# Summing the products of three batches at a time, mostly, in place of two, in a bilinear pair layer on eight cores

## The chip, the cores and the metric

The kernel runs on 8 cores of one Trainium2 chip. Each core has 256 of the 2,048 samples and does the whole computation for them; nothing passes between cores. The metric is the device time in microseconds of the slowest core, as a median of runs. All arithmetic of the layers is in fp32.

## What is computed

The reference looks up 40 embeddings of 64 numbers for each sample, forms for each of the 780 pairs of fields (i, j) the bilinear value p W q with a 64x64 matrix of that pair, and puts the 780 values and 16 dense ones through a small network:

```python
    e = jnp.stack([tbl_0[ids[:, 0]], tbl_1[ids[:, 1]], ...], axis=1)      # (2048, 40, 64)
    p = inputs[:, rowidx]
    q = inputs[:, colidx]
    out = jnp.einsum('bie,fie,bif->bi', p, param, q)                      # 780 pairs
    h = jnp.concatenate([z, dense_ctx], axis=1)
    h = jnp.maximum(h @ W_top1 + b_top1, 0.0)
    h = jnp.maximum(h @ W_top2 + b_top2, 0.0)
    y = h @ W_top3
```

## The kernel before

**Embeddings.** Two fields make a couple, so there are 20. Four couples have tables of 1,000 rows, and their embeddings are made on TensorE by one-hot matrices (`turn_couple`, L441). The other 16 are gathered by GpSimd, four indirect DMAs per couple (L278), with a dummy addition between any two (L287, tile `space`) that spaces them. GpSimd runs up to five couples ahead of TensorE (L274). A gathered couple lies in `stage`; TensorE turns it with two transposes (L455, tile `turn`), ScalarE copies the result to `pT` (L326). Here the gathered couples are numbered 0 to 15, in the order in which they are turned.

**Bilinear products.** The pairs are cut into units, 2 units make a half and 2 halves a batch: 100 halves, 50 batches. `bilinear(h)` (L459) issues four matmuls for half h (L479), with 64 rows each, whose sums stand in T, in PSUM. T has three slots (`T_SLOTS`), so half h waits until VectorE has read half h - 3 (L465). VectorE multiplies each half of T with the other embedding of the pair (L421) into `prod`, which has room for four batches (`PROD_RING`, L420).

**Sums.** What is left is a sum over 64 rows for every pair. `reduce(b)` (L483) does it on TensorE: four matmuls with 32 columns each (L493) for the four units of batch b, accumulated in `z` over 16 batches. There are three such groups of 16 (48 batches); the last two batches are summed at the end (L500). After each group ScalarE copies z away (L334), and the next group's first sum waits for that (L488). The network (L518, L558, L564) follows at the end.

**The order on TensorE** is written out in L540 to L545: half after half, behind each half the sums that `reduced_after(h)` names, and then the turns of `TURN_AFTER`, a table that follows from which half needs which couple first. Before the change, `reduced_after` names two batches behind every fourth half (L236):

```python
            b = h // 2
            return [b - 2, b - 1] if h % 2 and b % 2 == 0 and b else []
```

So TensorE alternates between four halves (two batches) of bilinear products and the sums of the two batches before the last one. ScalarE goes through the same list to place its copies of z.

**Parameters.** SP loads two batches of matrices at a time, 512 KB (L255), into a ring of ten, and issues the load for batch b when 2(b - 5) halves are done (L253). The load that is issued after 22 halves is the one for batches 16 and 17.

In the profile every fp32 matmul stands as two instructions. So a half is x8 there, a batch of sums x8, and a turn, x2, one each for its two transposes.

Of the kernel before, what the change touches and what calls it, by code (L numbers as in the profile page):

```python
# [21 lines left out]
SLOTS = 16  # L22
# [53 lines left out]
FULL_GROUPS = NU // UNITS_PER_GROUP  # L76
GROUPS = FULL_GROUPS + 1
W1_BLOCKS = 2 * FULL_GROUPS + 1
CTX_ROW = 2 * 2 * (BATCHES - FULL_GROUPS * SLOTS)


def units_of(h):
# [12 lines left out]
def build(B, CTX, table_rows, H1, H2):  # L95
# [27 lines left out]
    with ctx:  # L123
# [107 lines left out]

        def reduced_after(h):


            b = h // 2
            return [b - 2, b - 1] if h % 2 and b % 2 == 0 and b else []  # L236

        @block.sync
        def _(sp):
# [51 lines left out]
        def _(act):  # L291
# [64 lines left out]
            for h in range(-1, HALVES):  # L356
                for b in reduced_after(h):
                    if (b + 1) % SLOTS == 0:
                        take_z(b // SLOTS)
                for F in TURN_AFTER.get(h, ()):  # L360
                    if F not in LOOKED_COUPLES:
                        take_couple(F)
# [63 lines left out]
        def _(pe):  # L426
# [113 lines left out]
            for h in range(HALVES):  # L540
                bilinear(h)
                for b in reduced_after(h):
                    reduce(b)
                for F in TURN_AFTER.get(h, ()):
                    turn_couple(F)  # L545
# [93 lines left out]
```

How the kernel before makes its waits and increments, by code:

```python
        @block.sync  # L238
# [4 lines left out]
                    table = tables[LOOKED[k]].rearrange("(p t) e -> p (t e)", t=SLICES)  # L243
                    for rows in (slice(0, SPREAD_ROWS), slice(SPREAD_ROWS, SLICE_ROWS)):
                        sp.dma_start(looked_tables[rows, k, :, :].rearrange("p t e -> p (t e)"),
                                     table[rows]).then_inc(tables_loaded[n], 16)
            for b in range(BATCHES):
                n, rest = divmod(b, BATCHES_PER_LOAD)
                if not rest:
                    assert LOADED_AHEAD + BATCHES_PER_LOAD <= W_RING
                    if b >= EAGER_LOADS:
                        sp.wait_ge(T_ready, max(2 * (b - LOADED_AHEAD), b - EAGER_LOADS + 1))
                    at = b % W_RING
                    sp.dma_start(w[:, at:at + BATCHES_PER_LOAD, :].rearrange("p b c -> p (b c)"),
                                 param_in[n]).then_inc(w_loaded[at // BATCHES_PER_LOAD], 16)
                k = b - TOWER_AT
                if 0 <= k < W1_BLOCKS:
                    sp.dma_start(w1[:, k, :], w1_in[k]).then_inc(w1_loaded[k], 16)
                if k == W1_BLOCKS:
                    sp.dma_start(w2[:, :, :], w2_in).then_inc(tower_loaded, 16)
                    sp.dma_start(small[:, :], small_in).then_inc(tower_loaded, 16)
            sp.wait_ge(y_ready, 1)
            sp.dma_start(out, y_sb[:, :]).then_inc(y_stored, 16)
            sp.wait_ge(y_stored, 16)
```

## Time and profile before

| | us |
|---|---|
| median of 3 runs | 193.54 (193.26 to 193.6) |
| the profiled execution: its time | 193.47 |
| the profiled execution: span of its slowest core, 3 | 191.9 |
| spans of the eight cores | 190.7 to 191.9 |
| busy on core 3: TensorE (PE) | 185.3 |
| VectorE (DVE) | 130.8 |
| GpSimd (POOL) | 94.9 |
| ScalarE (ACT) | 27.2 |

The time is 1.6 us over the span of the slowest core: what lies before its first and behind its last instruction. A busy TensorE is not one at its peak: in the profile, matmuls are pipelined, and short waits between them do not show as idle time. They show in the weight loads (PEld), whose groups are broken where a matmul had to wait, and in the chain of waits, where a stretch of matmuls takes longer than its count.

### The profile page before, as it was taken

Reading aid. Unit: us, or ns where it says so; the run is one execution under the profiler, and the core shown is the slowest. Engines: PE = TensorE matmul, PEld = TensorE weight load, DVE = VectorE, ACT = ScalarE, POOL = GpSimd, SP = SyncE. Lnnn points to the kernel's source line nnn. Section 1 sums busy time; section 2 is a strip of 40 time slices with the busy share of each in tenths; the row PEclk is TensorE's granted clock in tenths of the full one; section 3 lists DMA queues with packets and bytes.
Section 4 is the critical chain, followed back from the end, with each engine's and each line's share of the span. In section 5 each row is a group of like instructions: output and inputs, shape, how many; then the busy total and the mean of one; then the engine's idle time right before and its main releaser. Section 6 shows DMA issues by size and latency. Waiting matters only on the chain.

```text
span 191.9 us, 3962 instructions; the slowest of 8 cores (190.7 to 191.9 us)
## 1 busy us (share of the span) xinstructions
PE 185.3 (97%) x1470; PEld 115.9 (60%) x1470; DVE 130.8 (68%) x129; ACT 27.2 (14%) x56; POOL 94.9 (49%) x130
## 2 busy tenths in 40 slices
PE   6998999999997999999999999999999999999995
PEld 5466775566544655466555576555666555587682
DVE  2599286976677677977779877779877779850000
ACT  4869410000000001000000000100001000010032
POOL 2888888998888888988888800000000000000000
PEclk9999999999999999999999999999999999999999
DMA  5894156224441454668543223332033300000000
GB/s 79 234 285 153 21 162 204 66 87 133 130 119 35 130 180 138 187 230 268 160 132 86 75 103 113 109 108 77 37 111 113 109 0 3 0 0 3 0 0 0
DMA packets 8654, 20.05 MB, mean 105 GB/s; under 512 B 2239, under 2 KB 2384, under 8 KB 8636
## 3 DMA queue, kind: packets, MB, share of 16 engines
q1 hardware_dynamic: 6274, 17.56, 28.4%
q0 software_dynamic: 2048, 2.10, 6.0%
q8 instruction: 12, 0.20, 0.5%
q10 hardware_dynamic: 314, 0.14, 0.3%
q14 instruction: 6, 0.05, 0.1%
HBM read 19.80 MB, written 0.00 MB: 103 GB/s over the span
## 4 chain that ended last, share of the span: by engine, by line
PE 67%; POOL 24%; DMA 4%; issue 3%; ACT 0%; POOLq 0%; ACTq 0%
PE T L479 37%; PE z L493 18%; POOL stage L278 16%; POOL space L287 8%; PE T L518 7%; DMA stage<-tbl,idx 3%; PE turn L455 2%; PE T L558 2%; PE z L500 1%; DMA idx<-ids 1%; PE T L564 1%; PE z L505 0%; ACT h L372 0%; POOLq L286 0%; ACT y_sb L375 0%
## 5 line engine op out<-in xcount | busy, mean ns | idle before, releaser
L421 DVE TENSOR_TENSOR prod<-T,pT 128x1024 f32<-128x1024 f32 x100 | 115.9, 1218 | 35.5 <-PE T L479 29.7
L479 PE MATMUL T<-pT,w 64*128 64x256 f32 x800 | 97.5, 388 | 0.0
L479 PEld LDWEIGHTS T<-pT,w 64*128 64x128 f32 x800 | 74.2, 186 | 27.9 <-issue 21.8
L278 POOL DMA_INDIRECT stage<-tbl,idx x64 | 61.8, 965 | 12.9 <-POOL space L287 9.2
L493 PE MATMUL z<-prod,consts_sb 128*32 128x512 f32 x384 | 46.2, 598 | 0.0
L287 POOL TENSOR_TENSOR space<-space 128x200 f32<-128x200 f32 x61 | 32.7, 536 | 1.1
L493 PEld LDWEIGHTS z<-prod,consts_sb 128*32 128x32 f32 x384 | 10.0, 109 | 22.3 <-issue 22.3
L326 ACT COPY pT<-turn 128x256 f32<-128x256 f32 x16 | 6.0, 372 | 101.0 <-PE turn L455 83.1
L441 PE MATMUL T<-onehot,looked_tables 125*64 125x256 f32 x128 | 15.0, 382 | 1.4 <-ACT onehot L317 0.7
L389 DVE TENSOR_SCALAR onehot<-ids_everywhere,row_of_sb 125x512 f32<-125x512 f32 x24 | 13.5, 637 | 2.2 <-issue 2.2
L441 PEld LDWEIGHTS T<-onehot,looked_tables 125*64 125x64 f32 x128 | 10.4, 136 | 5.9 <-issue 3.6
L518 PE MATMUL T<-zs,w_sb 128*128 128x256 f32 x56 | 12.6, 383 | 0.0
L518 PEld LDWEIGHTS T<-zs,w_sb 128*128 128x128 f32 x56 | 10.5, 190 | 2.1 <-issue 0.7
L334 ACT COPY zs<-z 128x512 f32<-128x512 f32 (+1 forms) x4 | 2.1, 532 | 46.9 <-PE z L493 35.9
L455 PEld LDWEIGHTS turn<-consts_sb,stage 128*128 128x128 f32 x32 | 3.2, 140 | 9.0 <-issue 9.0
L455 PE MATMUL turn<-consts_sb,stage 128*128 128x128 f32 x32 | 7.0, 300 | 1.1 <-DMA stage<-tbl,idx 1.1
L528 PE MATMUL T<-zeros 128*128 128x256 f32 x12 | 4.9, 569 | 1.7 <-DVE zeros L406 1.7
L309 ACT ACTIVATE distance<-ids_everywhere,row_of_sb 125x512 f32<-125x512 f32 x8 | 5.4, 722 | 0.1
L317 ACT ACTIVATE onehot<-distance,ones 125x512 f32<-125x512 f32 x8 | 5.3, 712 | 0.0
L528 PEld LDWEIGHTS T<-zeros 128*128 128x128 f32 x12 | 3.2, 283 | 2.5 <-issue 1.9
L558 PE MATMUL T<-h,w_sb 128*128 128x256 f32 x16 | 3.7, 384 | 0.0
L558 PEld LDWEIGHTS T<-h,w_sb 128*128 128x128 f32 x16 | 3.0, 190 | 0.6 <-issue 0.2
(32 smaller groups left out, 19.0 us busy)
## 6 DMA issues: line engine op xcount, KB each, us to landing
w<-param SPq DMA_DIRECT2D x25, 512.0 KB
looked_tables<-tbl SPq DMA_DIRECT2D x8, 224.0 KB
w_sb<-w SPq DMA_DIRECT2D x7, 256.0 KB
stage<-tbl,idx POOLq DMA_INDIRECT x64
w_sb<-w SPq DMA_DIRECT2D x1, 512.0 KB
looked_tables<-tbl SPq DMA_DIRECT2D x8, 26.0 KB
consts_sb<-consts ACTq DMA_DIRECT2D x1, 111.0 KB
idx<-ids SPq DMA_DIRECT2D x1, 40.0 KB, 2.0
```

The lines of the kernel that those rows point to most:

```text
L278: pool.indirect_dma_start(out=stage[:, n, c, x, :], out_offset=None, in_=tables[f][:, :], in_offset=bass.IndirectOffsetOnAxis(ap=idx[:, c, ...
L287: pool.tensor_tensor(space[:, 1, :], space[:, 0, :], space[:, 0, :], ALU.add).then_inc(spaced, 1)
L326: act.copy(pT[:, F, :], turned_values(F)).then_inc(p_ready, 1)
L389: dve.tensor_scalar(onehot[0:SLICE_ROWS, i % ONEHOTS, :], ids_everywhere[0:SLICE_ROWS, n, :], row_of[:, t:t + 1], None, ALU.is_equal).then ...
L421: dve.tensor_tensor(prod[:, b % PROD_RING, half, :, :, :], T_slot(h).rearrange("p (t v n) -> p t v n", t=2, v=UNITS_PER_HALF), couples_of( ...
L441: mm = pe.matmul(turned_values(F)[E * x:E * (x + 1), :], looked_tables[0:SLICE_ROWS, 2 * n + x, t, :], onehot[0:SLICE_ROWS, i % ONEHOTS, B ...
L455: mm = pe.transpose(turn[:, P * c:P * (c + 1)], stage[:, n, c, :, :].rearrange("p x e -> p (x e)"), ident)
L479: mm = pe.matmul(T_slot(h)[:, UNIT * t + B * v:UNIT * t + B * (v + 1)], w[rows, b % W_RING, cols], pT[rows, couple, :], start=True, stop=True)
L493: mm = pe.matmul(z[32 * v:32 * v + 32, :].rearrange("p (t n) -> p t n", t=2), sel(s), prod[:, b % PROD_RING, half, :, u, :], start=(s == 0 ...
L518: mm = pe.matmul(h1_sums[:, B * m:B * (m + 1)], w1[:, k, P * m:P * (m + 1)], zs[:, g, B * t:B * (t + 1)], start=(k == 0 and B * m % UNIT = ...
L528: pe.matmul(T_slot(1)[:, 0:B], zeros[:, 0:P], zeros[:, :], start=True, stop=True)
L558: mm = pe.matmul(h2_sums[m], w2[:, k, P * m:P * (m + 1)], h1[:, k, :], start=(k == 0), stop=(k == M1 - 1))
```

## The change

`reduced_after` is now read from a table, which is made for three groups of 16 batches as stretches of 3, 3, 3, 3, 2 and 2 batches. As before, a stretch stands behind the second half of the batch that follows it: batches b to b + size - 1 behind half 2(b + size) + 1.

```diff
+def summed_after():
+    after, b = {}, 0
+    for size in (3, 3, 3, 3, 2, 2) * FULL_GROUPS:
+        after[2 * (b + size) + 1] = list(range(b, b + size))
+        b += size
+    assert b == FULL_GROUPS * SLOTS
+    return after
+
+
+SUMMED_AFTER = summed_after()
...
         def reduced_after(h):
 
-
-            b = h // 2
-            return [b - 2, b - 1] if h % 2 and b % 2 == 0 and b else []
+            return SUMMED_AFTER.get(h, [])
```

Lines behind it move by 12: L479, L493 and L455 of before are L491, L505 and L467 after. Only TensorE's order changes. There x4 is one half (four matmuls), x8 are the sums of two batches and x12 of three.

TensorE from behind the turn of gathered couple 5 to that of couple 7 and on to the next sums, before:

```order
L479 MATMUL T<-pT,w 128x256 x4
L493 MATMUL z<-prod,consts_sb 32x512 x8
L479 MATMUL T<-pT,w 128x256 x12
L455 MATMUL turn<-consts_sb,stage 128x128 x2
L479 MATMUL T<-pT,w 128x256 x4
L493 MATMUL z<-prod,consts_sb 32x512 x8
L479 MATMUL T<-pT,w 128x256 x12
L455 MATMUL turn<-consts_sb,stage 128x128 x2
L479 MATMUL T<-pT,w 128x256 x4
L493 MATMUL z<-prod,consts_sb 32x512 x8
```

and after:

```order
L491 MATMUL T<-pT,w 128x256 x12
L505 MATMUL z<-prod,consts_sb 32x512 x12
L491 MATMUL T<-pT,w 128x256 x4
L467 MATMUL turn<-consts_sb,stage 128x128 x2
L491 MATMUL T<-pT,w 128x256 x16
L467 MATMUL turn<-consts_sb,stage 128x128 x2
L491 MATMUL T<-pT,w 128x256 x4
L505 MATMUL z<-prod,consts_sb 32x512 x12
```

The last turn of each piece is that of couple 7. The halves ahead of it are the same; the sums ahead of it were of 10 batches in 5 stretches, from the start of the kernel on, and are now of 9 in 3.

TensorE around the turn of couple 12, after the first group and a half, before:

```order
L493 MATMUL z<-prod,consts_sb 32x512 x8
L455 MATMUL turn<-consts_sb,stage 128x128 x2
L479 MATMUL T<-pT,w 128x256 x16
L493 MATMUL z<-prod,consts_sb 32x512 x8
L479 MATMUL T<-pT,w 128x256 x16
L493 MATMUL z<-prod,consts_sb 32x512 x8
L455 MATMUL turn<-consts_sb,stage 128x128 x2
L479 MATMUL T<-pT,w 128x256 x16
```

and after:

```order
L491 MATMUL T<-pT,w 128x256 x16
L467 MATMUL turn<-consts_sb,stage 128x128 x2
L491 MATMUL T<-pT,w 128x256 x8
L505 MATMUL z<-prod,consts_sb 32x512 x12
L491 MATMUL T<-pT,w 128x256 x24
L505 MATMUL z<-prod,consts_sb 32x512 x12
L467 MATMUL turn<-consts_sb,stage 128x128 x2
L491 MATMUL T<-pT,w 128x256 x16
```

The first turn of each piece is that of couple 11: it stood right behind sums and stands now between halves. Where there were runs of four halves there is now one of six (x24), and three batches of sums on both sides of it. In all, the sums stand in 24 stretches before and in 18 after, 12 of three batches and 6 of two.

## Rows read from the trace of the kernel before

**Rows 1.** The page of core 3: span, TensorE's busy time, granted clock in 40 slices.

```profile
span 191.9 us, 3962 instructions; the slowest of 8 cores (190.7 to 191.9 us)
...
PE 185.3 (97%) x1470; PEld 115.9 (60%) x1470; DVE 130.8 (68%) x129; ACT 27.2 (14%) x56; POOL 94.9 (49%) x130
...
PEclk9999999999999999999999999999999999999999
```

**Rows 2.** The cores: span and mean granted clock.

```profile
core 3: 191.9 us, clock 1.000
...
core 5: 191.8 us, clock 1.000
...
core 7: 191.3 us, clock 1.000
```

**Rows 3.** The waits on core 3: us in total, times, longest us.

```profile
DVE prod L421 <- PE T L479: 29.7, 24, 1.8
...
PE turn L455 <- DMA stage<-tbl,idx: 1.1, 1, 1.1
```

**Rows 4.** The chain of waits, core 3, in order: start us, us, what.

```profile
69.39 1.06 PE T L479 x8
70.45 0.37 PE turn L455 x2
70.82 2.79 PE T L479 x24
73.61 1.85 PE z L493 x16
...
122.38 3.75 PE T L479 x32
126.14 1.85 PE z L493 x16
```

**Rows 5.** The timeline, 160 to 170 us, core 3: start us, us, engine, line, tiles.

```profile
162.41 2.46 PEld L479 LDWEIGHTS T<-pT,w 64*128 64x128 f32 x24 [0.84 <-issue]
...
163.74 4.62 DVE L421 TENSOR_TENSOR prod<-T,pT 128x1024 f32<-128x1024 f32 x4 [0.99 <-PE T L479]
165.07 0.76 PEld L479 LDWEIGHTS T<-pT,w 64*128 64x128 f32 x8 [0.20 <-issue]
166.17 0.16 PEld L493 LDWEIGHTS z<-prod,consts_sb 128*32 128x32 f32 x8 [0.33 <-issue]
...
166.62 0.13 PEld L493 LDWEIGHTS z<-prod,consts_sb 128*32 128x32 f32 x4 [0.30 <-issue]
167.06 0.13 PEld L493 LDWEIGHTS z<-prod,consts_sb 128*32 128x32 f32 x4 [0.30 <-issue]
...
169.34 1.22 DVE L421 TENSOR_TENSOR prod<-T,pT 128x1024 f32<-128x1024 f32 x1 [0.99 <-PE T L479]
```

**Rows 6.** The chain of waits, core 3, at the turn of couple 7.

```profile
55.07 5.25 DMA stage<-tbl,idx
60.32 0.14 issue
60.45 0.41 PE turn L455 x2
```

**Rows 7.** The timeline, 54.5 to 55.5 us, core 3: SP's issue of a parameter load.

```profile
54.75 0.33 SPq L255 DMA_DIRECT2D w<-param  x1
```

**Rows 8.** The chain of waits of core 5, at the turn of couple 7.

```profile
55.48 4.74 DMA stage<-tbl,idx
60.22 0.14 issue
60.36 0.41 PE turn L455 x2
```

**Rows 9.** The chain of waits of core 4, at the turn of couple 7.

```profile
55.58 4.09 DMA stage<-tbl,idx
```

**Rows 10.** The timeline of TensorE on core 0, 58 to 61.5 us.

```profile
59.34 0.44 PE L455 MATMUL turn<-consts_sb,stage 128*128 128x128 f32 x2
```

**Rows 11.** Groups of instructions: the gathers, busy us, mean ns, idle before and releasers.

```profile
L278 POOL DMA_INDIRECT stage<-tbl,idx x64 | 61.8, 965 | 12.9 <-POOL space L287 9.2 <-DMA idx<-ids 2.6 <-issue 1.1
```

## The prediction

> **What bounds the kernel now.** I read the page first, then the span of each core, the waits, the chain of waits and the timeline of TensorE and VectorE. TensorE is busy in 97% of the span at full granted clock (1.00, which is the 2.4 GHz level) [rows 1, 2], so the question is only how its time is made up. Two other limits show through. VectorE waited 29.7 us for the bilinear products T [rows 3]: it is idle part of the time, so on average it is not the limit, but the next paragraph shows that within a stretch it is. And once, on the slowest core, TensorE waited 1.1 us for a gather, the one of couple 7 [rows 3, 6].
>
> **The price list, from the chain.** A bilinear stretch of one half takes 1.06 us and one of three halves 2.79 [rows 4]: 0.865 per half and 0.195 for the start and end of the stretch. Two batches of sums take 1.85 us [rows 4]; the weight loads of a sum follow each other every 0.43 us, two such steps per batch [rows 5], so a batch is 0.86 and the remaining 0.13 is the stretch's own. One alternation from bilinear to sums and back so costs 0.195 + 0.13 = 0.33 us that is no work. A turn (two transposes) is 0.37; if it stands inside a bilinear stretch it costs 0.195 more, since it makes two stretches of one.
>
> A stretch of four halves should be 0.195 + 4 x 0.865 = 3.655 and takes 3.76 (the chain's 3.75 ends 0.01 before the next piece starts) [rows 4]: 0.105 us of waiting. The timeline shows for whom [rows 5]. The stretch's first load is at 162.41, VectorE takes the first half at 163.74, 1.33 later. Its four products take 4.62 us and a single one 1.22, so the step from one to the next is (4.62 - 1.22) / 3 = 1.13 us, longer than the 0.865 at which TensorE makes halves. T has three slots, so the fourth half needs the first product done: 163.74 + 1.22 = 164.96, and the fourth half's load comes at 165.07, 0.11 later. From that late load to the first load of the sums are 1.10 us. In a longer stretch TensorE is therefore handed a slot every 1.13 us.
>
> **The change, part by part.** Nothing is added or removed; sums move on TensorE alone.
>
> (1) *Switches.* 24 stretches of sums become 18: 6 x 0.33 = 2.0 us saved.
>
> (2) *Turns.* Those of couples 2, 11 and 14 of the gathered ones (numbered from 0) stood right behind sums and now stand inside a bilinear stretch: 3 x 0.195 = 0.6 us lost.
>
> (3) *Long bilinear stretches.* For a run of six halves without a turn the sixth half's load comes 1.33 + 2 x 1.13 + 1.22 + 0.11 = 4.92 after the first, and the sums 1.10 later: 6.02, where 0.195 + 6 x 0.865 = 5.385 would do. The wait is 0.64 us; by the same steps a run of five waits 0.37, and a run of four 0.105 as now. From the turn of couple 7 on, the order before has 14 unbroken runs of four (1.47 us of waits). The order after has 7 of four, one of five and 3 of six: 0.735 + 0.37 + 3 x 0.64 = 3.03. Runs broken by a turn give VectorE 0.57 us to catch up. Three or four of those are now longer in all; no row shows their wait. Below it is bounded by 0, as in the pieces of three of 2.79, and above by a run of four's 0.105 each: I take 0.2 in all. Together 3.03 + 0.2 - 1.47 = 1.76 us lost.
>
> (4) *One batch moves past the gather.* Before the turn of couple 7, 10 batches were summed in 5 stretches; now 9 in 3. So TensorE reaches that turn earlier by 0.86 + 2 x 0.33 = 1.52 us, less 0.195 for couple 2's turn and 0.2 for two new runs of four: 1.1 us. After it, it has 0.86 more to do, and 4 stretches of sums fewer.
>
> (5) *Others.* VectorE needs a product buffer back only for the batch four on, whose T is queued behind the same sums: no wait. The copies of z stand after the same halves (33, 65, 97), and the next group's first sum comes later than before, not sooner. GpSimd's gathers waited for its own spacing, never for TensorE [rows 11], and run five couples ahead: their pace stays. SP issues parameter loads at counts of finished halves, five batches ahead, so they shift with TensorE by a us at most and the weights stay early. What shifts with them is (4)'s transfer, below.
>
> **The sum.** From couple 7's turn on: +0.86 - 4 x 0.33 + 2 x 0.195 + 1.76 = **+1.7 us**. Before it: **-1.1 us**, if nothing holds TensorE there. A core on which no gather is waited for loses 0.6.
>
> But there is a gather to wait for. On core 3 couple 7's last gather started at 55.07 and landed 5.25 later, and its turn ran at 60.45 [rows 6]; on core 5 it landed 4.74 after its start, on core 4 4.09 [rows 8, 9]; on core 0 TensorE came to the turn at 59.34 and found it there, so it had landed by then [rows 10]. From that turn to the end it is 191.9 - 60.45 = 131.4 us on core 3 and the same on core 5 (191.8 - 60.36) [rows 2, 6, 8]. So a core that waits there ends at (landing + 0.13) + 131.4 + 1.7: the 1.1 us gained ahead of the turn turns into waiting. If the landing stays, core 3 ends 1.7 later.
>
> Does it stay? A parameter load of 512 KB was issued at 54.75, 0.3 ahead of that gather [rows 7], and shares the DMA engines with it. It is issued when 22 halves are done; that point comes 0.86 - 0.33 + 0.195 + 0.1 to 0.2 = 0.85 to 0.9 us later in the new order (9 batches in 3 stretches ahead of it, not 8 in 4), so on core 3 it will stand 0.55 behind the gather and should hold it up less. On other cores it starts elsewhere. No row tells by how much; the bounds are the 5.25 of core 3 and less than 4.09 of core 4. With eight cores, the latest decides; I take its turn at 59.95, 0.5 earlier than now, nearer to the end that was measured on two cores. Then the span is 59.95 + 131.4 + 1.7 = 193.05, **1.15 us more**, and the time 193.47 + 1.15 = **194.6 us**. The profiled execution's 193.47 is 0.07 under the median of the runs shown, 193.54.
>
> **A rule that says the reverse.** The row is the 0.33 us per alternation. The Trainium skill, "TensorEngine Tiling (Array Packing)", Key Properties, says that a change of the tiling mode, and not of the tile alone, drains TensorE; here bilinear products use 64-row tiles and sums 32-column tiles. By that rule alone fewer alternations are pure gain: the first rival. By the rows, the drain is paid for a reason: it falls into the time in which VectorE empties T.
>
> **The rivals.**
> *Only the switches count.* Longer stretches would run at 0.865 per half, with no more waits than now. For it: 0.33 us six times is certain, and VectorE is idle 0.99 us per two batches [rows 5]. Against: the idle time lies where T is empty, after the sums, and the fourth half waits already. It decides if VectorE's step falls below TensorE's 0.865, from 1.13. Then the part after couple 7's turn is +0.86 - 1.32 + 0.39 = -0.07, with the same landing 193.4, with one 0.5 earlier 192.9 and with no gather waited for -2.0 + 0.6: 192.1. Not slower.
> *The gather lands as late as now, or later.* Then all of the +1.7 shows: 195.2, and up to 195.5 if one core's load falls worse. For it: on cores 4 and 5 the restart is at other times, and a load may move towards the gather instead of away.
> *The gather lands early on all cores.* Then the slowest is a core as 7, at 191.3 [rows 2], plus 0.6: 191.9, no more than the slowest now; with the landing just binding, some 0.3 more. Time 193.5 to 194.1.
> That the change does not do what it says is excluded by the order.
>
> **How the numbers follow.** Forecast 0.52 (own range 194.2 to 195.0), later gather 0.2, early gather 0.2, switches only 0.08. The range 193.8 to 195.4 leaves out the last and the low half of the early gather, and the top of the late one. What a measurement here can tell from no change is 0.2%, 0.39 us, so no change is 193.15 to 193.93. Faster: nearly all of the switches-only case that does not wait for the gather, 0.05. Same: its rest and half of the early gather, 0.12. Slower: 0.83.
>
> **What would show it.** In the profile after: three stretches of bilinear matmuls of 6.0 us (x48 in the chain), with weight loads in groups of 8 that follow late by about 0.2 us; sums of three batches in 0.13 + 3 x 0.86 = 2.7 us; VectorE's wait for T up by a few us; the turn of couple 7 after a wait of 1.5 to 2.3 us for the gather on at least one core; from it to the end 133.1 us. Wrong if x48 takes 5.4 us, if the time from that turn to the end is not near 133.1, or if the gather of couple 7 lands by 58.5 everywhere.

## The result, and the profile after

The changed kernel takes 195.1 us (median of 9 runs) against 193.6 for the one before (9 runs), a ratio of 1.0073 with a 95% interval of 1.0053 to 1.0094: about 1.4 us slower. The profiled execution took 195.1 us, its slowest core, 0, 193.5. In some runs, of the kernel before too, two or more cores ran for long with a lowered clock and took some 10% longer, and a few others lay over 1.5% above the fastest of their kernel; all ratios here leave such runs out (of `placed` below 9 of 13, of `ahead_two` 4 of 13, of the two `space100` kernels every one, which is why only their cores 4 to 7 are compared, whose clock held in the profiled execution).

The cores of the kernel after (span, mean granted clock), which answer to [rows 2]:

```profile
core 0: 193.5 us, clock 0.991
core 1: 191.8 us, clock 1.000
...
core 3: 192.3 us, clock 1.000
...
core 7: 192.6 us, clock 0.991
```

The chain of waits on core 3 at the turn of couple 7, with the same columns as [rows 6]:

```profile
54.80 4.15 DMA stage<-tbl,idx
58.95 0.14 issue
59.09 0.41 PE turn L467 x2
59.50 1.06 PE T L491 x8
60.56 2.71 PE z L505 x24
```

From the turn to the end it is 192.3 - 59.09 = 133.2 us, where the kernel before has 131.4. The prediction's price list gave 133.1. On the other cores whose clock held, the distance is the same: core 1, say, turned couple 7 at 58.53. The sums of three take 2.71 us, as 0.13 + 3 x 0.86 said.

Now the slowest core, 0; first its chain, at that turn and at the first run of six halves:

```profile
55.07 3.49 DMA stage<-tbl,idx
58.56 0.14 issue
58.70 0.41 PE turn L467 x2
59.11 1.55 PE T L491 x8
60.65 3.87 PE z L505 x24
64.52 3.75 PE T L491 x32
...
102.64 6.02 PE T L491 x48
108.66 2.71 PE z L505 x24
```

The run of six (x48) takes 6.02 us, to the hundredth what was worked out from [rows 5]. The timeline of the same stretch shows why:

```profile
102.57 2.46 PEld L491 LDWEIGHTS T<-pT,w 64*128 64x128 f32 x24 [0.84 <-issue]
...
103.89 5.75 DVE L433 TENSOR_TENSOR prod<-T,pT 128x1024 f32<-128x1024 f32 x5 [1.88 <-PE T L491]
...
105.23 0.76 PEld L491 LDWEIGHTS T<-pT,w 64*128 64x128 f32 x8 [0.20 <-issue]
...
106.36 0.76 PEld L491 LDWEIGHTS T<-pT,w 64*128 64x128 f32 x8 [0.37 <-issue]
...
107.49 0.76 PEld L491 LDWEIGHTS T<-pT,w 64*128 64x128 f32 x8 [0.37 <-issue]
```

Three halves' loads follow each other (x24); then each half's loads (x8) come 1.13 us after the last ones: 105.23, 106.36, 107.49. That is VectorE's step. And VectorE had waited 1.88 us for the first half of this run, behind sums of three, where it waits 0.99 behind sums of two [rows 5]: it is too slow inside a run, and idle during the sums.

But the half behind couple 7's turn takes 1.55 us on this core and the three sums 3.87, where core 3 has 1.06 and 2.71. TensorE's turn, with its wait, and the busy times by stretch of core 0 (PE, PEld, DVE, ACT, POOL, then the granted clock, the DMA engines' share, GB/s) say why:

```profile
58.70 0.41 PE L467 MATMUL turn<-consts_sb,stage 128*128 128x128 f32 x2 [1.83 <-DMA stage<-tbl,idx]
```

```profile
60.00:62.00 2.00, 2.00 (x12) 0.40 (x12) 1.23 (x1) 0.00 (x0) 1.75 (x3) 0.50 0.14 21
57.00:66.00 9.00, 7.30 (x48) 3.29 (x50) 3.43 (x4) 0.37 (x1) 8.11 (x11) 0.81 0.36 110
66.00:193.00 127.00, 125.32 (x996) 77.98 (x992) 84.99 (x74) 8.33 (x20) 39.31 (x54) 1.00 0.28 89
```

The granted clock averaged 0.81 in the 9 us from 57 to 66, and 0.50 from 60 to 62: for a part of them TensorE ran at 1.2 GHz in place of 2.4. Just before its turn, it had stood idle for 1.8 us, waiting for the gather. So on core 0 the distance from the turn to the end is 193.5 - 58.70 = 134.8 us, 1.6 more than on core 3. No step of the prediction had this. Core 7's mean clock of 0.991 comes from elsewhere, from 0.84 and 0.82 between 5 and 15 us; it came to couple 7's turn at 59.33 without a wait there, later than all others, and took 133.3 us from there.

### The profile page after: what moved, and what is told of

Read it like the earlier page. It is cut to its first block, busy times and chain, and to the rows that moved or that the text cites. A ratio compares the mean times of both kernels' runs of the same rounds, so it can differ in the third digit from the quotient of the medians.

```text
span 193.5 us, 3962 instructions; the slowest of 8 cores (191.3 to 193.5 us)
## 1 busy us (share of the span) xinstructions
PE 186.7 (96%) x1470; PEld 116.1 (60%) x1470; DVE 130.4 (67%) x129; ACT 27.1 (14%) x56; POOL 95.1 (49%) x130
## 4 chain that ended last, share of the span: by engine, by line
PE 68%; POOL 24%; issue 3%; DMA 3%; ACT 0%; POOLq 0%; ACTq 0%
PE T L491 38%; PE z L505 19%; POOL stage L290 16%; POOL space L299 8%; PE T L530 6%; DMA stage<-tbl,idx 2%; PE turn L467 2%; PE T L570 2%; PE z L512 1%; DMA idx<-ids 1%; PE T L576 1%; PE z L517 0%; ACT h L384 0%; POOLq L298 0%; ACT y_sb L387 0%
## 5 line engine op out<-in xcount | busy, mean ns | idle before, releaser
L491 PE MATMUL T<-pT,w 64*128 64x256 f32 x800 | 99.2, 390 | 0.0
L491 PEld LDWEIGHTS T<-pT,w 64*128 64x128 f32 x800 | 74.5, 187 | 27.6 <-issue 21.8
L505 PE MATMUL z<-prod,consts_sb 128*32 128x512 f32 x384 | 46.1, 610 | 0.0
L505 PEld LDWEIGHTS z<-prod,consts_sb 128*32 128x32 f32 x384 | 10.8, 111 | 25.2 <-issue 25.2
L453 PE MATMUL T<-onehot,looked_tables 125*64 125x256 f32 x128 | 14.4, 381 | 0.3 <-DVE onehot L401 0.3
L453 PEld LDWEIGHTS T<-onehot,looked_tables 125*64 125x64 f32 x128 | 9.6, 136 | 5.0 <-issue 3.2
L467 PE MATMUL turn<-consts_sb,stage 128*128 128x128 f32 x32 | 6.9, 299 | 2.2 <-DMA stage<-tbl,idx 2.2
L467 PEld LDWEIGHTS turn<-consts_sb,stage 128*128 128x128 f32 x32 | 3.2, 140 | 8.6 <-issue 8.6
```

Source lines behind the costliest of these rows:

```text
L453: mm = pe.matmul(turned_values(F)[E * x:E * (x + 1), :], looked_tables[0:SLICE_ROWS, 2 * n + x, t, :], onehot[0:SLICE_ROWS, i % ONEHOTS, B ...
L467: mm = pe.transpose(turn[:, P * c:P * (c + 1)], stage[:, n, c, :, :].rearrange("p x e -> p (x e)"), ident)
L491: mm = pe.matmul(T_slot(h)[:, UNIT * t + B * v:UNIT * t + B * (v + 1)], w[rows, b % W_RING, cols], pT[rows, couple, :], start=True, stop=True)
L505: mm = pe.matmul(z[32 * v:32 * v + 32, :].rearrange("p (t n) -> p t n", t=2), sel(s), prod[:, b % PROD_RING, half, :, u, :], start=(s == 0 ...
```

## Experiments

Two readings were to be told apart. One, the prediction's: the loss is made of many small waits of TensorE for VectorE in the longer runs, less the alternations saved, and couple 7's gather decides how much of it shows. The other: longer stretches are good in themselves, and the loss comes from the gather and what follows its wait. A number that hardly depends on the gather is the distance from couple 7's turn to the end, on cores whose clock held; it is compared throughout, beside the times.

**Gathers earlier.** In both kernels `SPACE = 200` became `SPACE = 100`, so that GpSimd gathers faster.

With stretches of two:

> Stretches of two as before, but GpSimd's dummy addition between two gathers covers 100 columns in place of 200, so every gather comes earlier and no turn should wait for one. My theory: TensorE's own order is untouched (four halves 3.76 us, sums of two 1.85), only the gather waits go: the slowest core falls from 191.9 to about 191.3 (core 7 of before, which waited for no gather), time 192.7 to 193.1. Rival (the dummy additions protect the parameter loads): weights arrive late, bilinear stretches lengthen, time 194 or more.

With stretches of three:

> Stretches of three, mostly, with the same short dummy addition. My theory: without gather waits the order alone costs +0.6 us against the stretches of two with the same dummy addition (6 x 0.33 saved, 0.6 lost at three turns, 2.0 lost in longer waits for T), so slowest core about 191.9 to 192.1 and time 193.3 to 193.7; six halves still take 6.02 us in the chain and no core shows a lowered clock in the middle of the span. Rival (the change is slower only through the gather of couple 7 and what follows its wait): then it ends level with the stretches of two or 1.4 us under them.

The times, 225.6 and 228.2 us, come from cores 0 to 3, but for one run, and are no answer. On core 4 of the two profiled executions no turn waited for a gather and the clock was 1.000. In both its first bilinear product starts at 21.62 us. Cores 4 of the two, in that order:

```profile
core 4: 188.9 us, clock 1.000
```

```profile
core 4: 189.5 us, clock 1.000
```

The order of three costs 0.6 us with no gather in play, as forecast, and its run of six takes 6.02 here too. Cores 5 to 7 say the same: from the first bilinear product to the end, cores 4 to 7 take 167.2 to 167.4 us with stretches of two and 167.9 to 168.0 with stretches of three. That falls on the side of the first reading. The forecasts of 192.7 to 193.1 and 193.3 to 193.7 for the times missed: in the two profiled executions with the shorter spacing, cores 0 to 3 took 205 to 225 us at clocks of 0.946 to 0.983. Why was not followed.

**A narrower VectorE.** Each product covers half the samples, so the outputs of the other half lack their products:

```diff
+            dve.memset(prod[:, :, :, :, :, B // 2:B].rearrange("p r h t v n -> p (r h t v) n"), 0.0)
...
-                dve.tensor_tensor(prod[:, b % PROD_RING, half, :, :, :],
-                                  T_slot(h).rearrange("p (t v n) -> p t v n", t=2, v=UNITS_PER_HALF),
-                                  couples_of(h), ALU.mult).then_inc(prod_ready, 1)
+                dve.tensor_tensor(prod[:, b % PROD_RING, half, :, :, 0:B // 2],
+                                  T_slot(h).rearrange("p (t v n) -> p t v n", t=2, v=UNITS_PER_HALF)[:, :, :, 0:B // 2],
+                                  couples_of(h)[:, :, :, 0:B // 2], ALU.mult).then_inc(prod_ready, 1)
```

> VectorE multiplies only the first 128 of the 256 samples of each half (the other half of the products is zero, set once at the start, some 4 us of VectorE before the one-hots), so the outputs of half the samples lack their products. Stretches of two. My theory: VectorE's step falls from 1.13 to about 0.6 us, under TensorE's 0.865, and no run waits for T: four halves take 3.65 us in the chain in place of 3.76, 14 x 0.105 = 1.5 us less from couple 7's turn on; the start costs up to 4 us. Rival (the 0.1 us of the fourth half is TensorE's own, not VectorE's): 3.76 stays.

> The same narrow VectorE with stretches of three, mostly (outputs of half the samples lack their products). My theory: six halves take 5.39 us in place of 6.02, and with no waits for T the order of three is now the faster one: 6 x 0.33 saved, 0.6 lost at the turns, so 1.4 us under the narrow stretches of two. Rival (long runs lose time in TensorE itself, or the alternation costs nothing that can be saved): six halves stay near 6.0, and the order of three is level with or slower than that of two.

The chain of the narrow kernel of two, core 1: a run of four takes 3.65 us, not 3.76.

```profile
111.12 3.65 PE T L480 x32
114.77 1.85 PE z L494 x16
```

And of the narrow kernel of three, core 1: a run of six takes 5.38, not 6.02, and one of five 4.52, not 4.89.

```profile
101.89 5.38 PE T L492 x48
107.27 2.71 PE z L506 x24
...
138.49 4.52 PE T L492 x40
```

One product takes VectorE 0.69 us here, where it took 1.22. So all waiting inside the runs was for VectorE. From the turn to the end the kernels now take 130.0 us (two) and 129.9 (three): of the 1.8 us between the two orders with the full VectorE, nothing is left. The forecast for the times failed, though: 193.85 against 193.91 us, ratios to the kernel before of 1.0014 (0.9977 to 1.005) and 0.9992 (0.9956 to 1.0029), level where 1.4 us less was expected. That sum had counted the gain ahead of couple 7's turn, and TensorE waited there for the gather (1.5 us on core 1 of the narrow kernel of three). The clock has a part in it too: of the narrow kernel of three, the slowest core had a mean clock of 0.99 in 8 of the 10 runs that count, of the narrow kernel of two in 3 of 10 (0.98 or 0.99); where in the span it fell, only the profiled executions show. There, core 0 of the kernel of three lost it behind a wait of 1.6 us at couple 7, and ended at 192.3, the others at 190.1 to 190.8. Behind the turn the saving of the alternations just pays for the batch that was moved past it. It is what the prediction's rival "only the switches count" says of a VectorE that is faster than TensorE, with its -0.07 us and its gather.

**The two parts of the change apart.** Stretches of three in the first group only, and in the others only:

```diff
-    for size in (3, 3, 3, 3, 2, 2) * FULL_GROUPS:
+    for size in (3, 3, 3, 3, 2, 2) + (2,) * 16:
```

```diff
-    for size in (3, 3, 3, 3, 2, 2) * FULL_GROUPS:
+    for size in (2,) * 8 + (3, 3, 3, 3, 2, 2) * 2:
```

> Stretches of three, mostly, in the first group of 16 batches alone, of two in the others. It has what the change does ahead of couple 7's turn and the batch that it moves past it. My theory, by the price list: from couple 7's turn to the end 131.4 + 0.86 for the moved batch, and nearly nothing for the rest of that group: 132.2 to 132.4 on cores whose clock holds; ahead of the turn TensorE is 1.1 us earlier, and waits for the gather longer than the kernel before. Time 193.7 to 194.6. Rival (the moved batch costs nothing since the gather hides it): 131.4.

> Stretches of two in the first group, of three, mostly, in the second and third. Nothing changes ahead of couple 7's turn. My theory: from that turn to the end the long runs cost what they cost in the whole change less the first group: 3 runs of six and one of five against runs of four, two turns more inside runs, four stretches of sums fewer, together +0.8: 132.2 us; the two parts add up to the whole change's 133.2. Time 194.1 to 194.7. Rival (fewer stretches are a gain where no gather is in play): under 131.4.

The first: core 1 turned couple 7 at 59.84 and ended at 192.2, 132.4 us later; 194.66 us, ratio 1.0066 (1.0032 to 1.01). The second: core 4 turned at 59.10 and ended at 191.5, 132.4 later; 194.49 us, ratio 1.0058 (1.0035 to 1.0081). The first distance stands where it was expected (its time 0.06 above its range), the second 0.2 above. So the two mechanisms are separate and of like size: 0.9 us for work moved to the wrong side of a gather, 1.0 for longer runs, net of the alternations that they save. The distances add to the 1.8 us of the whole change. The times do not: each part alone shows nearly as much as the two together, and the intervals overlap. That the latest core of each run decides the time, and not the mean, may be why; no run shows it.

**Further in both directions.** All stretches of four batches, `(4, 4, 4, 4) * FULL_GROUPS`, and all of one, `(1,) * 16 * FULL_GROUPS`:

> All stretches of four batches: 12 of them. My theory: a run of eight halves without a turn takes 1.33 + 4 x 1.13 + 1.22 + 0.11 + 1.10 = 8.28 us where 7.12 would do, sums of four take 0.13 + 4 x 0.86 = 3.57; from couple 7's turn to the end 2 batches more (+1.72), 9 alternations fewer (-2.97), waits up by some 7.4: 131.4 + 6.2 = 137.6 us where the clock holds. Time 198.5 to 200.5. Rival (the loss of the change is a single one at its gather): 133 to 135.

> All stretches of one batch: 48 of them, between runs of two halves. My theory: no run waits for T, and every alternation is paid: from couple 7's turn to the end 18 alternations more (+5.9), one batch less (-0.86), no waits (-1.5): 131.4 + 3.6 = 135.0, or 135.3 if an alternation is nearer to 0.34. TensorE comes to that turn 2.6 us later and waits for no gather. Time 199 to 200.5. Rival (an alternation is nearly free, its 0.33 us is part of the waits): 131 or less.

The chain of the kernel of four, core 4, a run of eight halves and its sums:

```profile
100.39 8.28 PE T L491 x64
108.67 3.57 PE z L505 x32
```

and of the kernel of one, core 4:

```profile
97.12 1.00 PE z L505 x8
98.12 1.93 PE T L491 x16
```

Both pieces of four are as forecast, and the distances are 196.6 - 59.09 = 137.5 us (forecast 137.6) and 197.0 - 61.76 = 135.2 (135.0 to 135.3). The times are 199.0 us, ratio 1.0299 (1.024 to 1.0358), and 198.9, under the 199 that was expected, ratio 1.0274 (1.0223 to 1.0325). So an alternation is paid in full where TensorE does not wait for VectorE, and a long run loses more than the alternations that it saves: of one, two, four and the changed kernel's three and two, stretches of two stand lowest.

**The clock after a wait.** `SPACE = 240` in the changed kernel, to make all cores wait longer; then the same with matmuls of zeros ahead of the wait:

```diff
+                if n == 7:
+                    for _ in range(6):
+                        pe.matmul(turn[:, :], zeros[:, 0:P], zeros[:, :], start=True, stop=True)
                 pe.wait_ge(gathered[n], 16 * 2 * BLOCKS)
```

> Stretches of three, mostly, and GpSimd's dummy addition over 240 columns in place of 200, so every gather comes later: some 0.08 us each, 2 to 2.5 us by couple 7, and TensorE waits 3 to 4.5 us there on every core. My theory: a TensorE that stood idle this long has its granted clock lowered to 1.2 GHz for a while, as core 0 of the changed kernel, and on the cores where that happens couple 7's turn to the end takes 133.2 + 1.6 = 134.8 us or a little more; slowest core 196 to 198. Rival (core 0's extra 1.6 us was chance and had nothing to do with the wait): no core shows a lowered clock there, and the distance stays 133.2.

> The same, with six matmuls of zeros (128 rows, 256 columns, results never used) ahead of couple 7's wait, 2.6 us of work in place of idleness. My theory: the gather lands when it did, the clock stays at 2.4 GHz, and from couple 7's turn to the end it is 133.2 us on every core; the time is 1 to 1.7 us under the unfilled one. Rival (the lowered clock comes from something else, or the sums behind the turn are slow by themselves): the distance stays at 134.8 on some cores.

The waits at couple 7 were 1.1 to 2.0 us, not the 3 to 4.5 expected, as earlier couples' gathers were now waited for too. Of the eight cores, one lost its clock there, core 4, and it was the slowest of the eight:

```profile
57.49 3.10 DMA stage<-tbl,idx
60.59 0.14 issue
60.73 0.41 PE turn L467 x2
61.14 1.06 PE T L491 x8
62.20 4.41 PE z L505 x24
```

Its sums of three took 4.41 us, and from the turn to the end it is 195.6 - 60.73 = 134.9; the other seven have 133.2 or 133.3. One of these, core 6, had lost its clock before, at couple 4, behind a wait of 1.6 us (0.81 in the 9 us from 41 on). With the filling no core lost its clock at couple 7, and the distance is 133.2 to 133.3 on all eight (194.4 - 61.18 on core 0). But core 4 of that run lost it at couple 4, where nothing was filled: 1.9 us of wait, and a granted clock of 0.81 in the 9 us around it. The times are 197.17 (ratio 1.0157, 1.0106 to 1.0207) and 197.27 us (1.0172, 1.013 to 1.0214): the filling gained nothing, since its 2.7 us of matmuls were longer than the waits that they filled. The traces, the two `space100` kernels aside, show seven falls to 1.2 GHz in the middle of a span, and each came behind a wait of 1.6 to 2.4 us for a gather; the rival, that core 0's fall had nothing to do with its wait, is hard to hold against that. But that the filling prevents a fall is not shown by one in eight against none in eight.

**Two orders that follow.** One batch moved to the right side of the gather, in the kernel of two:

```diff
             b = h // 2
+            moved = {24: [10], 25: [], 29: [11, 12, 13]}
+            if h in moved:
+                return moved[h]
             return [b - 2, b - 1] if h % 2 and b % 2 == 0 and b else []
```

> Stretches of two as before, but batch 10 is summed right ahead of couple 7's turn, and 11, 12 and 13 together behind half 29. By the same price list: from that turn on, 1.06 + 1.85 + 3.76 + 1.85 becomes 4.89 (a run of five) + 2.71, 0.9 us less; TensorE comes to the turn 1.0 us later, at 59.3 to 60.8, when the gather has mostly landed. Cores that waited there gain up to 0.9, the others lose 0.1. Slowest core 191.2 to 191.6, time 192.8 to 193.4. Rival (a later turn of couple 7 delays what hangs on it): 193.6 or more.

and 22 stretches placed one by one (half, batches):

```diff
-    for size in (3, 3, 3, 3, 2, 2) * FULL_GROUPS:
-        after[2 * (b + size) + 1] = list(range(b, b + size))
+    for h, size in ((3, 1), (8, 2), (12, 3), (16, 1), (20, 3), (24, 1), (28, 3), (33, 2),
+                    (39, 3), (45, 3), (51, 2), (55, 3), (61, 3), (65, 2), (69, 1), (73, 2),
+                    (76, 1), (79, 3), (85, 3), (89, 2), (93, 1), (96, 3)):
+        after[h] = list(range(b, b + size))
         b += size
```

> 22 stretches, of one to three batches, each placed so that no run of halves is longer than four without a turn, and eight turns (of couples 1, 3, 4, 5, 6, 7, 12 and 13) stand right behind sums, against five before; batch 10 comes just ahead of couple 7's turn. By the price list against the kernel before: two alternations fewer (-0.66), three turns more behind sums (-0.59), one run of four fewer (-0.1), and 0.2 for runs cut by a turn: -1.1 us on a core that waits for no gather, up to 1.7 on one that did. Slowest core 190.0 to 190.6, time 191.8 to 192.5. Rival (the sums may not be moved so close to their products or the gathers bind at couples 4 to 6 instead): 193 or more.

The first took 193.0 us beside 193.95 for the kernel before, a ratio of 0.9962 (0.9932 to 0.9991). From the turn to the end core 0 took 191.0 - 60.60 = 130.4 us, as the price list says to 0.1 (131.4 - 0.9). The second ratio is 0.9957 (0.9923 to 0.9992); on core 4 the distance is 189.2 - 59.27 = 129.9, and core 0, which waited 2.4 us for the gather and lost its clock, has 191.8 - 60.37 = 131.4. The 4 runs that its ratio counts took 192.5 to 193.4 us, not the 191.8 to 192.5 expected, and its median over all 13 was 215.1. It is therefore nothing to use as it stands. `ahead_two` beats the kernel before by 0.1 to 0.7%, and so, by the ratios, the changed one.

## Why the prediction came out as it did

The forecast was 194.6 us (193.8 to 195.4); measured were 195.1.

- *The price list and the sum behind the turn: right.* 133.1 was forecast and 133.2 to 133.3 measured on seven of eight cores. The run of six takes 6.02 as forecast; take VectorE's slowness away and 5.38 remains. The 0.2 us for runs cut by a turn was a little low: pieces of three halves behind such a turn take 2.96 us on core 0 in place of 2.79, twice. The load groups inside the long runs follow 0.37 us late (once 0.20), not "about 0.2".
- *The net of the whole, without a gather, +0.6: right.* 188.9 against 189.5 on like cores.
- *The batch moved past the gather: right.* The first group alone raises the distance by 0.9 to 1.0 us.
- *Where the gather lands: on core 3 the direction right, the size off.* The parameter load moved behind the gather on core 3 as forecast: the gather starts at 54.80, the load is issued at 55.42, 0.6 later. But the step "I take its turn at 59.95", for the latest core, met turns from 58.40 to 59.09 on the cores that waited in the profiled execution, with landings 3.3 and 4.15 us after the start on cores 1 and 3. By the sum alone the cores that waited end by 59.09 + 133.2 = 192.3, as core 3 did, 0.7 us under the forecast span. That the place of the load decides the landing is not shown: it was issued 1.0 us ahead of the gather on core 1 (landing 3.3) and 0.6 behind it on core 3 (4.15).
- *What was missing: the clock.* The prediction foresaw a wait of 1.5 to 2.3 us at couple 7 and gave it no price of its own. On core 0 it cost 1.6 us. Of the eight runs of the changed kernel that the ratio counts, the slowest core had a mean clock of 0.990 or 0.991 in five (spans up to 193.7), and 1.000 in three; those three spans are 193.1, 193.1 and 193.4 us. So a span like the forecast's 193.05 also comes without a lowered clock. An estimate: with 133.2 us behind it, couple 7's turn stood at 59.9 to 60.2 there, near the 59.95 of the forecast; but those runs have no trace, and that a later gather was the reason is not shown. In the profiled execution the forecast's size came out nearly right by luck, through a cause that it did not name.
- *The rule on the drain.* "TensorEngine Tiling (Array Packing)", Key Properties, in the Trainium skill says that a change of tiling mode drains TensorE. The runs agree in so far as an alternation has a price: with one batch per stretch 18 more alternations behind the turn cost 135.2 - 131.4 + 0.86 + 1.47 = 6.1 us, 0.34 each. What it would have made of this change, a gain, does not appear: with VectorE faster than TensorE the two orders are level, 130.0 and 129.9 us from the turn on, as the saving there only pays for the moved batch.

## What to carry to other kernels

Price an alternation, and then ask what the engine behind it does meanwhile: a pause between two kinds of work can be the time in which the consumer empties its buffers. Here, with three slots and a consumer of 1.13 us per piece against a producer of 0.865, the fourth piece of a run waits 0.1 us and every further one 0.27, so that a run of six loses about what two alternations cost (0.64 against 0.66). Where one transfer holds the critical path, count the work on each side of its wait: work moved ahead of it is free as long as it fits into the wait, work moved behind it is paid, and what is gained ahead becomes waiting.

## What was not expected of the hardware

After idle times of some 1.6 to 2.4 us in front of a turn, TensorE's granted clock fell to 1.2 GHz on some cores, which cost 1.5 to 1.7 us at couple 7: after 1.8 us on core 0 of the changed kernel, after 1.8 on core 4 of `wait_three`, after 2.4 on core 0 of `placed`. On others it held: core 1 of the changed kernel waited 1.9 us and core 6 of `group1_three` 2.0, and both have clocks of 1.00 behind it. The length of the wait alone does not tell them apart: of the 22 waits of 1.6 us or more behind the first 20 us that the traces show (`space100` aside), 7 were followed by a fall. Nor did the fall always come with the wait's end: on core 0 of the changed kernel and on core 4 of `wait_three` the turn itself still took 0.41 us, as at the full clock, and only what came behind it was slow, the half on the one (1.55 us in place of 1.06) and the sums on the other (4.41 in place of 2.71); on core 0 of `placed` the turn too was slow (0.66). The Trainium skill, "TensorE: Matmul & The Clock Gate", section "HAM oscillation — how this bites in real kernels", describes matmuls that start at half the clock behind a wait for a transfer. The rows agree with it on core 0 of `placed`, and on the other two but for the first matmuls behind the wait.
